# V's stores from ScalarE's queue, split key loads, and one-hot matrices made by ScalarE alone in a graph-attention kernel

## What was changed

In the first pass the V stores are issued from ScalarE's queue, one at the head of each unit, and the key loads (16) stand behind the first, second and third quarter of the edge loads, in parts of 5, 5 and 6. In the second pass GpSimd no longer makes the 128x512 array of distances: it makes the places and copies the weights into the V tile; ScalarE makes |place - column| with four Abs instructions of 128 columns (the place as bias, a scale of -1), and then the Relu as before.

```diff
@@ score_phase, sync
-            for n in range(BODY - 1):
-                load_edges(n, n)
-            for c in range(CHUNKS):
-                sp.dma_start(g.gap[c * HEADS:(c + 1) * HEADS, :],
...
-            with sp.Fori(0, TRIPS - 1) as i:
-                for p in range(BODY):
-                    load_edges(i * BODY + p + BODY - 1, (p + BODY - 1) % BODY)
-                    store_values(i, i * BODY + p, p)
...
+            for quarter in range(4):
+                load_trips(quarter * TRIPS // 4, (quarter + 1) * TRIPS // 4)
+                for c in range(quarter * CHUNKS // 3, min((quarter + 1) * CHUNKS // 3, CHUNKS)):
+                    sp.dma_start(g.gap[c * HEADS:(c + 1) * HEADS, :],
...
@@ score_phase, scalar
+            def store_values(i, n, p):
+                rows_landed(act, k_in, i, p)
+                act.dma_start(v_units[:, bass.ds(n, 1), :, :].rearrange("p o s d -> p (o s) d"),
+                              k[:, p, :, D:2 * D]).then_inc(v_out[p], 16)
...
                 for p in range(BODY):
                     n = i * BODY + p
+                    store_values(i, n, p)
                     if not last_trip:
                         stage_rows(n + BODY, p)
@@ gather_phase, scalar
-                    nc.scalar.copy(v[:, r, :, D:ACC], g.scores[:, bass.ds(base, UNIT), :]).then_inc(exp_in, 1)
-                    act.wait_ge(apart_ready, j + 1)
-                    nc.scalar.activation(far[:, r % 2, :], apart[:, r, :], ACT.Abs).then_inc(far_ready, 1)
+                    act.wait_ge(placed, j + 1)
+                    for s in range(UNIT):
+                        nc.scalar.activation(far[:, r % 2, s, :], g.iota_row[:], ACT.Abs, bias=place[:, r, s:s + 1],
+                                             scale=-1.0).then_inc(far_ready, 1)
                     act.wait_ge(summed, j + 1)
...
@@ gather_phase, gpsimd
+                    pool.wait_ge(far_ready, (j + 1) * UNIT)
                     nc.gpsimd.tensor_tensor(place[:, r, :], g.rel[:, bass.ds(base, UNIT)],
                                             bcast(g.first_key[:, bass.ds(j, 1)], [P, UNIT]), ALU.subtract).then_inc(placed, 1)
-                    nc.gpsimd.tensor_tensor(apart[:, r, :].rearrange("p (s m) -> p s m", s=UNIT),
-                                            bcast(g.iota_row[:, None, :], [P, UNIT, P]),
-                                            bcast(place[:, r, :][:, :, None], [P, UNIT, P]), ALU.subtract).then_inc(apart_ready, 1)
+                    pool.wait_ge(summed, j + 1)
+                    nc.gpsimd.tensor_copy(v[:, r, :, D:ACC], g.scores[:, bass.ds(base, UNIT), :]).then_inc(exp_in, 1)
```

More of the change, by code:

```diff
@@ L549, in _, with load_trips @@
                 sp.dma_start(we[s * ED:(s + 1) * ED, s * DH:(s + 1) * DH], a.We).then_inc(w_in, 16)
[L550 to L554, removed]
-            for n in range(BODY - 1):
-                load_edges(n, n)
-            for c in range(CHUNKS):
-                sp.dma_start(g.gap[c * HEADS:(c + 1) * HEADS, :],
-                             bcast(a.keys_d[0:1, c * CHUNK:c * CHUNK + CHUNK + 1], [HEADS, CHUNK + 1])).then_inc(keys_in, 16)
-            with sp.Fori(0, TRIPS - 1) as i:
-                for p in range(BODY):
-                    load_edges(i * BODY + p + BODY - 1, (p + BODY - 1) % BODY)
-                    store_values(i, i * BODY + p, p)
[L566 to L570, removed]
+            def load_trips(first, end):
+                with sp.Fori(first, end) as i:
+                    for p in range(BODY):
+                        load_edges(i * BODY + p, p)
+            for quarter in range(4):
+                load_trips(quarter * TRIPS // 4, (quarter + 1) * TRIPS // 4)
+                for c in range(quarter * CHUNKS // 3, min((quarter + 1) * CHUNKS // 3, CHUNKS)):
+                    sp.dma_start(g.gap[c * HEADS:(c + 1) * HEADS, :],
+                                 bcast(a.keys_d[0:1, c * CHUNK:c * CHUNK + CHUNK + 1], [HEADS, CHUNK + 1])).then_inc(keys_in, 16)
             sp.wait_ge(keys_in, 16 * CHUNKS)
@@ L673, in _ @@
             trip(TRIPS - 1, True)
+            for p in range(BODY):
+                act.wait_ge(v_out[p], 16 * TRIPS + 16)
         @block.tensor
@@ L882, in gather_phase @@
         place = t.sb("place_v", [P, RING, UNIT])
-        apart = t.sb("apart", [P, RING, UNIT * P], bf16)
-        far = t.sb("far_v", [P, 2, UNIT * P], bf16)
+        far = t.sb("far_v", [P, 2, UNIT, P], bf16)
         one_p = t.sb("one_pv", [P, 1])
@@ L890, in gather_phase @@
         cleared, exp_in = t.sem("ag_cleared"), t.sem("ag_exp_in")
-        apart_ready, far_ready = t.sem("ag_apart"), t.sem("ag_far")
+        far_ready = t.sem("ag_far")
         summed, added = t.sem("ag_summed"), t.sem("ag_added")
@@ L914, in _ @@
                     j = i * RING + r
-                    base = base_of(mybir.EngineType.Activation, j)
+                    act.wait_ge(placed, j + 1)
+                    for s in range(UNIT):
+                        nc.scalar.activation(far[:, r % 2, s, :], g.iota_row[:], ACT.Abs, bias=place[:, r, s:s + 1],
+                                             scale=-1.0).then_inc(far_ready, 1)
                     act.wait_ge(summed, j + 1)
-                    nc.scalar.copy(v[:, r, :, D:ACC], g.scores[:, bass.ds(base, UNIT), :]).then_inc(exp_in, 1)
-                    act.wait_ge(apart_ready, j + 1)
-                    nc.scalar.activation(far[:, r % 2, :], apart[:, r, :], ACT.Abs).then_inc(far_ready, 1)
-                    act.wait_ge(far_ready, j + 1 + RING)
-                    nc.scalar.activation(onehot[:, r, :, :].rearrange("p s m -> p (s m)"), far[:, r % 2, :], ACT.Relu,
+                    act.wait_ge(far_ready, (j + 1 + RING) * UNIT)
+                    nc.scalar.activation(onehot[:, r, :, :], far[:, r % 2, :, :], ACT.Relu,
                                          bias=one_p[:], scale=-1.0).then_inc(selected, 1)
@@ L928, in _ @@
             nc.gpsimd.memset(one_p[:], 1.0).then_inc(cleared, 1)
-            pool.sem_inc(far_ready, RING)
+            pool.sem_inc(far_ready, RING * UNIT)
             with pool.Fori(0, LAPS) as i:
@@ L933, in _ @@
                     base = base_of(mybir.EngineType.Pool, j)
+                    pool.wait_ge(far_ready, (j + 1) * UNIT)
                     nc.gpsimd.tensor_tensor(place[:, r, :], g.rel[:, bass.ds(base, UNIT)],
                                             bcast(g.first_key[:, bass.ds(j, 1)], [P, UNIT]), ALU.subtract).then_inc(placed, 1)
-                    pool.wait_ge(placed, j + 1)
-                    pool.wait_ge(far_ready, j + 1)
-                    nc.gpsimd.tensor_tensor(apart[:, r, :].rearrange("p (s m) -> p s m", s=UNIT),
-                                            bcast(g.iota_row[:, None, :], [P, UNIT, P]),
-                                            bcast(place[:, r, :][:, :, None], [P, UNIT, P]), ALU.subtract).then_inc(apart_ready, 1)
+                    pool.wait_ge(summed, j + 1)
+                    nc.gpsimd.tensor_copy(v[:, r, :, D:ACC], g.scores[:, bass.ds(base, UNIT), :]).then_inc(exp_in, 1)
         @block.vector
```

## The computation

```python
ep = ef @ We + be
scores = jnp.einsum('ehd,ehd->eh', q[dst], k[src] + ep[:, None, :]) * scale * ew[:, None]
m = jax.ops.segment_max(scores, dst, num_segments=n)
ex = jnp.exp(scores - m[dst])
s = jax.ops.segment_sum(ex, dst, num_segments=n)
out = jax.ops.segment_sum((ex / s[dst])[:, :, None] * v[src], dst, num_segments=n)
```

## The kernel as it stood

| what | value |
|---|---|
| median of 3 runs | 3258.58 us (3254.89 to 3279.11) |
| profiled execution, its span | 3257.28 us, 3255.5 us |
| first edge pass to the end of its DVE work | about 290 to 1402 us of the span |
| its three DVE operations, mean | 1221, 1214 and 1212 ns |
| second edge pass | about 1530 to 2110 us of the span |
| its PE matmuls (L989), busy in all | 502.4 us x1984 |
| its DVE multiply (L951), mean | 1710 ns x248 |
| its DVE addition (L959), mean | 429 ns x248 |
| its POOL operations (L935, L940), mean | 1150 and 1046 ns x248 |
| its ACT operations (L918, L921, L923), mean | 218, 625 and 722 ns x248 |

### Its profile

How to read it: one execution, slowest core, us unless ns; L and a number is a source line. 1 busy time by engine, 2 the same in 40 slices (tenths; PEclk the granted TensorE clock), 3 DMA queues, 4 the chain that set the end, 5 groups by cost and what they waited for, 6 DMA issues and landing times. The chain is left out here.

```text
span 3255.5 us, 51135 instructions
## 1 busy us (share of the span) xinstructions
PE 2384.5 (73%) x10583; PEld 1752.0 (54%) x10584; DVE 1856.2 (57%) x2281; ACT 1147.6 (35%) x2339; POOL 1689.2 (52%) x1681
## 2 busy tenths in 40 slices
PE   0892667767666766622888888899999850499997
PEld 0451444444444444411666666567888840488886
DVE  7552666666666666688999999753333340122221
ACT  2441222222222222302666666443333323233332
POOL 2343767777767777701999999500000017344444
PEclk8996776666666667665999999999999855799999
DMA  5126999999999999991777777720000332244443
GB/s 131 68 84 170 327 319 326 321 317 327 316 319 318 317 324 324 328 229 50 231 232 233 232 232 232 206 68 19 16 19 19 113 114 104 65 70 69 68 71 55
DMA packets 480214, 601.01 MB, mean 185 GB/s; under 512 B 51550, under 2 KB 414001, under 8 KB 479939
## 3 DMA queue, kind: packets, MB, share of 16 engines
q1 hardware_dynamic: 392108, 353.66, 36.0%
q0 software_dynamic: 87952, 247.12, 26.3%
q10 hardware_dynamic: 135, 0.00, 0.0%
HBM read 428.51 MB, written 172.12 MB: 184 GB/s over the span
## 5 line engine op out<-in xcount | busy, mean ns | idle before, releaser
L589 POOL DMA_INDIRECT x_or_keys<-kv_table,k_stage x832 | 786.4, 945 | 353.2 <-issue 244.7
L989 PE MATMUL sum_ps<-v_rows,onehot_v 128*128 128x264 f32 x1984 | 502.4, 397 | 76.0 <-issue 57.9
L989 PEld LDWEIGHTS sum_ps<-v_rows,onehot_v 128*128 128x128 f32 x1984 | 358.6, 190 | 219.7 <-issue 150.0
L708 PE MATMUL q_ps<-r,onehotT 128*128 x1664 | 458.0, 378 | 13.4 <-ACT onehotT L651 12.9
L951 DVE TENSOR_TENSOR v_rows<-v_rows 128x1024 f32<-128x1024 f32 x248 | 424.2, 1710 | 33.9 <-issue 31.5
L608 DVE TENSOR_TENSOR x_or_keys<-x_or_keys,ep_ps 128x1024 f32<-128x1024 f32 x208 | 253.9, 1221 | 311.2 <-DMA x_or_keys<-kv_table,k_stage 294.7
L691 PE MATMUL ep_ps<-we,ef 128*128 128x64 f32 x832 | 192.2, 373 | 296.0 <-DMA ef<-in_ef_t 290.0
L691 PEld LDWEIGHTS ep_ps<-we,ef 128*128 128x128 f32 x832 | 157.3, 266 | 383.5 <-DMA ef<-in_ef_t 374.7
L1583 POOL DMA_INDIRECT out<-res_m,x_m x112 | 189.0, 1687 | 263.9 <-DVE res_m L1608 238.8
L657 ACT COPY k_stage<-src 128x4 int32 x204 | 39.4, 193 | 792.6 <-DVE x_or_keys L608 770.6
L615 DVE TENSOR_TENSOR x_or_keys<-x_or_keys,q_ps 128x1024 f32<-128x1024 f32 x208 | 252.6, 1214 | 112.5 <-PE q_ps L708 110.4
(11 more groups left out here) (257 smaller groups left out, 3659.3 us busy)
## 6 DMA issues: line engine op xcount, KB each, us to landing
v_rows<-v_by_step SPq DMA_DIRECT2D x248, 512.0 KB, 4.4
v_by_step<-x_or_keys SPq DMA_DIRECT2D x208, 512.0 KB
ef<-in_ef_t SPq DMA_DIRECT2D x832, 32.0 KB
slots_table<-zeros SPq DMA_DIRECT2D x2, 7196.0 KB, 52.2
x_m<-slots_table SPq DMA_DIRECT2D x56, 257.0 KB, 2.7
x_or_keys<-kv_table,k_stage POOLq DMA_INDIRECT x832
kv_table<-x_or_keys SPq DMA_DIRECT2D x50, 256.0 KB, 2.0
expert_w<-in_E SPq DMA_DIRECT2D x2, 4096.0 KB, 19.9
```

Source lines behind the costliest of these rows:

```text
L589: nc.gpsimd.indirect_dma_start(out=k[:, p, s, :], out_offset=None, in_=a.kv_d, in_offset=bass.IndirectOffsetOnAxis(ap=stage[:, p, s:s + 1] ...
L708: last = nc.tensor.matmul(q_ps[p % 2][:, s * D:(s + 1) * D], onehotT[:, p % 2, s, :], g.q[part][:, bass.ds(win, 1), :].rearrange("p o d -> ...
L989: last = nc.tensor.matmul(sum_ps[r][:, 0:ACC], onehot[:, r, s, :], v[:, r, s, :], start=(s == 0), stop=(s == UNIT - 1))
```

## Forecast, written ahead of the run

The prediction took the DMA engines to bound the first pass and TensorE's 2.02 us a group the second. From 3258.6 us it took 40 (second pass) and 15 (first pass's start): about 3204 us, range 3165 to 3255.

## Timing with the edit

Run time went down by 2.7%.

The kernel after takes 3173.86 us (median of 4 runs, 3170.56 to 3183.31), against 3256.73 us for the kernel before in the same session (4 runs): a ratio of 0.9731, 95% interval 0.9691 to 0.9772. It is 83 us faster. The profiled execution after took 3172.27 us with a span of 3170.4 us, 85.1 us less than before.

A forecast was written before the change was run, and what follows sets the result against it.

The forecast's parts named there:

- ScalarE's share: Second pass: four Abs of 128 columns cost 1.2 to 1.5 us; with the Relu's 0.72 us, ScalarE needs 2.0 to 2.2 us.
- the floor: Second pass: TensorE's 2.02 us of matmuls bounds a group once the distances leave GpSimd; 2.1 us a group expected.
- The feared case: Second pass: Abs 0.45 us each, ScalarE 2.5 us a group, 60 us lost, about 3300 us; slower by over 1%: 0.07.
- the step that failed: First pass: DMA engines set the pace at 332 GB/s; moving V's stores saves no bytes; only the start gains, 15 us.

## Afterwards

### Why the prediction was right in the second pass and wrong about the first

**The main cause, outright.** Two reliefs of about equal size made the kernel 83 us faster. In the first pass SyncE needed 5.31 us in the mean for what it issued and read for each unit of 512 edges, and never waited for data between 400 and 1300 us, while GpSimd's four gathers of a unit need 5.0 us. So V's stores and the edge loads went out late, and GpSimd, which may gather into a buffer only when its store has drained, paused. With the stores issued by ScalarE, GpSimd issues its gathers without a pause except while keys are loaded; with the stores alone put back on SyncE the pass ended 52.6 us later. In the second pass GpSimd's 128x512 subtraction and VectorE's multiply had held each other up; without the subtraction the multiply fell from 1.71 to 1.22 us.

**The second pass: right in mechanism and size.** The forecast took GpSimd and VectorE as both full in a group of 2.26 us, and the multiply as lengthened by GpSimd's work. It expected 2.1 us a group and 40 us saved; measured were 2.08 us and 43.2 us. That it is the contention and not GpSimd's own length was tested: with the subtraction computed again into an array that nothing reads, the multiply was back at 1775 ns, the pass took 50.5 us more, and the kernel 3227.27 us. In the trace of before, a group's 2.26 us is made of this chain: 1.04 us for the subtraction, 1.08 us from its end to the end of the multiply, 0.06 us to the end of the place operation, 0.08 us to the next subtraction. VectorE's addition, which has one input in PSUM, took 428 or 429 ns before, after and with the subtraction computed again. The Trainium skill (SBUF — State Buffer, "Who interferes with whom") says that a VectorE instruction with two SBUF inputs contends with a GpSimd instruction that reads SBUF, and that the later one is blocked until the first ends; by that rule, the multiply pays and the addition doesn't. The trace agrees: the multiply took 1.22 us without the subtraction and 1.71 and 1.78 us beside it, and the addition didn't change. Not quite all of the multiply waits: 1.08 us of it lie behind the subtraction's end, less than the 1.22 us that it takes alone.

**ScalarE's share: right; the floor: another.** An Abs of 128 columns was put at about 370 ns with some overlap, and ScalarE at 2.0 to 2.2 us a group; an Abs took 387 ns, four of them 1.28 us, and from one group's Abs to the next, where ScalarE doesn't wait, 1.94 us pass. The feared case, 0.45 us each without overlap and 2.5 us a group, did not come. The forecast's floor was TensorE's 2.02 us of matmuls, but one after the other they take 1.91 us a group (28 in 6.67 us). What holds the group at 2.08 us is the one-hot matrix, which ends 53.7 us of TensorE's 60.0 us idle: the tiny place operation, 0.2 us alone, is held until the multiply ends, and ScalarE, itself nearly full, waits for it in 57 of the 248 groups, about 0.5 us each time. So 2.1 us came out right by a limit next to the one named.

**The first pass: the step that failed.** The forecast said that the DMA engines set the pace, at a share of 1.00 and 332 GB/s, that a store from another queue moves no fewer bytes, and that only the start, with the keys, could gain, 15 us. It so put the stores' move at nothing. The pass gained 41.3 us, and not for that reason. A busy share of the DMA engines of 0.97 to 0.98 with 318 to 321 GB/s looked like full engines; the same kinds of transfers then moved at 337 to 341 GB/s with a share of 1.01 to 1.02. The engines had had some room left, and the pace came from the issue: GpSimd needs 0.95 + 0.30 = 1.25 us for a gather, 832 x 1.25 = 1040 us in all, and before it put out 74 to 77 in 100 us where 80 to 81 fit. The window that the forecast quoted for 332 GB/s already held 25 gathers in 30 us: it was one of the few without pauses, and its rate was taken for the ceiling.

**The parts of the first pass.** With the stores back on SyncE the pass ended 52.6 us later and the kernel took 3240.57 us. With the stores on ScalarE but all keys loaded at the start, the pass ended 10.8 us *earlier* than in the kernel after, and the kernel took 3164.45 us. So the stores gave 52 to 53 us, and the split of the keys, for which the forecast had counted a gain, cost 11: a part of the keys stops the gathers for about 20 us, three times, where all of them together at the start had stopped them once for 40. The 11 us are smaller than the spread of one kernel's times, so they rest on two pairs of traces that agree (split or not, with the stores on SyncE and on ScalarE) and on the stalls seen in them.

**Why the stores' place mattered.** Making only the edge loads wait for gathered rows again, with the stores left on ScalarE, cost 14.9 us of the 52.6. With the stores on SyncE, but half as many edge transfers (of other edges) and no reading of tile numbers, GpSimd put out 80 to 81 gathers in 100 us where no keys were loaded, and the kernel took 3183.08 us; bytes, queue and order were those of the slow case. So it was SyncE's time for a unit, and not that the transfers of stores and edge loads shared a queue. What filled that time is open in one part: the reading of four tile numbers took 1.34 us (median) before and 0.47 us after, and with 0.47 us SyncE would have needed about 4.4 us for a unit, less than the gathers. Its median was long only with the stores on SyncE; why was not tested. The Trainium skill (DMA: Bandwidth & Descriptors, "Issuing engines are not separate DMA queues") says that DMAs started on several engines run on the same DMA engines, and that only the issuing sequencer's time is saved, usually little against the transfer. The trace agrees with the first half: between 600 and 700 us the DMAs moved 339 GB/s with the stores from SyncE, once it had less to issue, and 341 GB/s with them from ScalarE. The saving was not little here, 52 us, because SyncE, with six transfers to issue and four numbers to read for every unit, had no time left.

**The total.** 3204 us was forecast and 3173.86 measured, inside the range of 3165 to 3255. For the first pass that was luck: its gain came by a way that the forecast had ruled out. Of the 30 us missed, 3 lie in the second pass and 26 in the first (41.3 instead of 15).

### What to carry to other kernels

When a DMA-heavy stage looks saturated by its share, count issues: gathers in 100 us against the time of one issue, and the sequencer's timeline, where a store that always follows the previous issue by a constant gap isn't waiting for its data. Give stores whose draining frees a buffer to a sequencer that has time. And where VectorE and GpSimd both look full in a stage, compare each operation's time with the same one elsewhere in the trace: work taken from one may shorten the other.

### What the runs showed of the hardware that was not expected

The 16 key loads (3.4 MB, each to 8 partitions) stop the first pass far longer than their bytes, which at 340 GB/s would take 10 us (an estimate): between 503 and 524 us of the kernel after, with five of them under way, the DMAs moved 168 GB/s instead of 340, and VectorE waited 20.33 us for gathered rows. Why they are slow was not tested.

SyncE's reading of four numbers took 0.47 us (median) with V's stores on ScalarE's queue and 1.34 us with them on its own.

The share of the DMA engines reads 0.98 at 321 GB/s and 1.02 at 341 GB/s of the same mix, so that a share near 1 didn't tell a full engine from one with 6% to spare.
